# First FFN of a macaron block: last weight chunk summed on VectorE, first gate tile in pieces, four gate products ahead

**Trace summary.** How to read it: one execution, slowest core, us unless ns; L and a number is a source line. 1 busy time by engine, 2 the same in 40 slices (tenths; PEclk the granted TensorE clock), 3 DMA queues, 4 the chain that set the end, 5 groups by cost and what they waited for, 6 DMA issues and landing times.

```text
span 1072.4 us, 16234 instructions
## 1 busy us (share of the span) xinstructions
PE 1048.4 (98%) x5234; PEld 795.8 (74%) x5234; DVE 645.3 (60%) x1331; ACT 553.9 (52%) x1465; POOL 443.1 (41%) x400
## 2 busy tenths in 40 slices
PE   4999999989999999999999999999999999999998
PEld 3444578878888888888888888888888888864443
DVE  6964632477568747756874775687477568753211
ACT  5434124567456646745664674566467456523310
POOL 1433200464636345463544645354464535223320
PEclk9999999999999999999999999999999999999999
DMA  9221043511303222130222213022221205000001
GB/s 375 107 108 59 6 147 87 193 63 38 128 1 79 50 98 66 35 128 1 79 50 99 68 32 128 1 79 51 99 74 26 79 1 184 19 1 0 1 20 59
DMA packets 36646, 78.16 MB, mean 73 GB/s; under 512 B 2112, under 2 KB 27200, under 8 KB 32480
## 3 DMA queue, kind: packets, MB, share of 16 engines
q1 hardware_dynamic: 36576, 77.28, 22.6%
HBM read 66.52 MB, written 10.75 MB: 72 GB/s over the span
## 4 chain that ended last, share of the span: by engine, by line
PE 94%; DVE 3%; ACT 1%; issue 1%; DMA 1%; POOL 0%; DVEq 0%; ACTq 0%
PE bank_u L1198 32%; PE bank_t L1198 20%; PE bank_g L1253 8%; PE bank_d L456 7%; PE bank_g L304 6%; PE bank_u L304 6%; PE bank_d L1198 6%; PE bank_g L751 4%; PE bank_g L1260 3%; PE bank_t L154 1%; DVE q L261 1%; DMA x<-in_x_in 1%; PE bank_u L770 1%; DVE q L267 0%; ACT q L231 0%
## 5 line engine op out<-in xcount | busy, mean ns | idle before, releaser
L1041 POOL TENSOR_TENSOR rot_sin<-rot_sin,rotary_and_mask 128x512 f32<-128x512 f32 x80 | 104.3, 1305 | 154.9 <-ACT rot_sin L1075 154.9
L1154 DVE SCALAR_TENSOR_TENSOR prob<-bank_d,stats,prob 128x128 f32<-128x128 f32 x384 | 105.7, 342 | 52.7 <-PE bank_d L1198 44.9
L1169 DVE SCALAR_TENSOR_TENSOR z<-bank_g,rinv,z 128x128 f32<-128x128 f32 x256 | 72.0, 344 | 59.3 <-POOL rinv L1058 58.4
L1198 PE MATMUL bank_u<-wg_hi,ax_hi 128*128 128x512 f32 x256 | 103.0, 402 | 0.0
L1198 PE MATMUL bank_u<-wo_hi,z_t_hi 128*128 128x512 f32 x256 | 103.0, 402 | 0.0
L1198 PE MATMUL bank_t<-ax_hi,wq_hi 128*128 128x512 f32 x256 | 101.1, 395 | 0.7 <-DVE rot_cos L1138 0.7
L1198 PE MATMUL bank_u<-wg_hi,ax_lo 128*128 128x512 f32 x256 | 100.1, 391 | 0.0
L1198 PE MATMUL bank_u<-wo_hi,z_t_lo 128*128 128x512 f32 x256 | 100.0, 391 | 0.0
L1198 PE MATMUL bank_u<-wg_lo,ax_hi 128*128 128x512 f32 x256 | 99.8, 390 | 0.0
L1198 PE MATMUL bank_t<-ax_hi,wq_lo 128*128 128x512 f32 x256 | 99.7, 390 | 0.0
L1198 PE MATMUL bank_t<-ax_lo,wq_hi 128*128 128x512 f32 x256 | 99.7, 389 | 0.0
(11 more groups left out here) (153 smaller groups left out, 2522.1 us busy)
## 6 DMA issues: line engine op xcount, KB each, us to landing
g_rows<-g_rows_dram SPq DMA_DIRECT2D x32, 512.0 KB, 5.2
raw_qo<-in_w_q SPq DMA_DIRECT2D x8, 1024.0 KB, 8.1
raw_g<-in_w_g SPq DMA_DIRECT2D x8, 1024.0 KB, 4.9
raw_qo<-in_w_o SPq DMA_DIRECT2D x8, 1024.0 KB, 4.9
ternary<-q SPq DMA_DIRECT2D x3, 1408.0 KB, 5.5
q<-ternary SPq DMA_DIRECT2D x3, 1408.0 KB, 8.8
v_by_head<-v_tiles SPq DMA_DIRECT2D x16, 256.0 KB, 2.3
v<-v_by_head SPq DMA_DIRECT2D x8, 512.0 KB, 5.0
```

The source lines that it names most:

```text
L1041: pool.tensor_tensor(rot_b[:, n % 2, :], rot_b[:, n % 2, :], sin, ALU.mult).then_inc(sin_done.sem, 1)
L1154: last = dve.scalar_tensor_tensor(out=p, in0=s_bank[n % 2][:, h * P:(h + 1) * P], scalar=dt(g, 2 * b + kc, h), in1=p, op0=ALU.mult, op1=AL ...
L1169: last = dve.scalar_tensor_tensor(out=zt, in0=y_bank[:, h * D:(h + 1) * D], scalar=rinv[:, n, h:h + 1], in1=zt, op0=ALU.mult, op1=ALU.mult)
L1198: last = pe.matmul(out, a(k)[i], b(k)[j], start=k == k_range[0] and n == 0, stop=k == k_range[-1] and n == 2)
```

**Old kernel.**

- median of 3 runs: 1074.06 us (1072.26 to 1074.92)
- profiled execution, its time / its span: 1074.26 us / 1072.4 us
- TensorE busy: 1048.4 us, 98% of the span
- VectorE busy: 645.3 us, 60%
- ScalarE busy: 553.9 us, 52%
- GpSimd busy: 443.1 us, 41%
- chain that ended last: TensorE 94%, VectorE 3%

**Reference program.**

```python
def _bitlinear(x, w):
    scale = jnp.mean(jnp.abs(w))
    q = jnp.round(jnp.clip(w / (scale + EPS), -1.0, 1.0))
    return x @ (q * scale).T

def ffn(x):                      # w_gate, w_up: 1376 x 512, w_down: 512 x 1376
    return _bitlinear(_bitlinear(x, w_gate) * _bitlinear(x, w_up), w_down)

x = x + 0.5 * ffn(_layernorm(x))         # x: 1024 tokens x 512
x = x + attention(_layernorm(x))
x = x + 0.5 * ffn(_layernorm(x))
```

**Modification.** The last of four chunks of |w| of the gate and the up matrix is summed by VectorE instead of ScalarE; the partial sums are added in PSUM by four accumulated products, and the thresholds read PSUM directly. The first gate tile is made in four pieces of 128 columns, and the first product waits for each piece. TensorE makes four gate products before the first up product (two more PSUM banks hold them), and stays four ahead in the first half; only gate tile 0 is split in two quarters of tokens. Gate tiles 7 to 10 are made in loop steps 1, 2, 4, 5 instead of 1, 3, 5, 7. The loops over the first half are unrolled. The load of the first four token tiles is split into two. The order of the products in the second FFN changes with it.

```diff
+GATE_LEAD = 4
+LATER_GATES = {1: 7, 2: 8, 4: 9, 5: 10}
+ACT_CHUNKS = KT - 1
...
+    def sum_last(self, dve, m, loaded):
+        dve.wait_ge(loaded, 16)
+        c = KT - 1
+        dve.reduce_sum(self.sums[:, m, c:c + 1], self.raw[m][:, c * FP:(c + 1) * FP], AX,
+                       apply_absolute_value=True).then_inc(self.last_summed, 1)
...
     def broadcast_sums(self, pe, m):
-        pe.wait_ge(self.summed[m], KT)
...
+        pe.wait_ge(self.summed[m], KT if m == 2 else ACT_CHUNKS)
+        for c in range(KT):
+            if m < 2 and c == ACT_CHUNKS:
+                pe.wait_ge(self.last_summed, m + 1)
+            last = pe.matmul(self.total[:, m:m + 1], self.ones[:, :], self.sums[:, m, c:c + 1], start=c == 0,
+                             stop=c == KT - 1)
+        last.then_inc(self.sum_bcast, 1)
...
+    def first_tile(self, dve):
+        for k in range(KT):
+            part, raw = self.q[0][:, k, 0:P], self._raw(0)[:, k, 0:P]
+            dve.tensor_scalar(part, raw, self.below[:, 0:1], None, ALU.is_lt).then_inc(self.first_neg, 1)
+            dve.wait_ge(self.first_neg, k + 1)
+            last = dve.scalar_tensor_tensor(out=part, in0=raw, scalar=self.above[:, 0:1], in1=part, op0=ALU.is_gt,
+                                            op1=ALU.subtract)
+            last.then_inc(self.first_q if k < KT - 1 else self.q_done[0].sem, 1)
...
+        pe.wait_ge(norm.lo_done.sem, norm.lo_done.now(0, HEADSTART // 2))
+        product(0, 0, 0, 0, head_gates[0], None, slice(0, HALF // 2), piece)
+        pe.wait_ge(norm.lo_done.sem, norm.lo_done.now(0, HEADSTART))
+        product(0, 0, 0, 0, head_gates[0], self.gate_ready, slice(HALF // 2, HALF))
+        for i in range(1, GATE_LEAD):
+            if self.first and i == GATE_LEAD - 1:
                 self.broadcast_sums(pe, 1)
+            head_gate(i)
         if self.up_free:
             pe.wait_ge(*self.up_free)
-        self.pairs(pe, 0, two, one)
+        for i in range(FT):
+            weights_ready(pe, 1, i)
+            pe.wait_ge(self.prod_ready.sem, self.prod_ready.last(0, i + 1))
+            product(1, 0, i, i, self.up_bank[i % 2], self.up_ready)
+            if i + GATE_LEAD < FT:
+                head_gate(i + GATE_LEAD)
+            if i % 2 and i // 2 + HEADSTART < NT:
+                norm.transpose(pe, i // 2 + HEADSTART, 0, 1)
...
-            if i % 2 == 1 and t < NT and self.first:
-                ternary(0, GATE_AHEAD + i // 2)
+            if self.first and i in LATER_GATES:
+                ternary(0, LATER_GATES[i])
...
-        for t in range(HEADSTART - 2, HEADSTART):
-            norm.lo(dve, t, t)
+        self.sum_last(dve, 0, last_loaded)
+        norm.lo(dve, HEADSTART - 2, HEADSTART - 2)
...
-        ternary(0, (0,))
-        ternary(0, (1, 2))
-        ternary(0, (3, 4))
+        ffn.first_tile(dve)
+        ffn.norm.lo(dve, HEADSTART - 1, HEADSTART - 1)
...
+        for i in range(2, GATE_LEAD):
+            ffn.is_below(dve, 0, i)
+            ffn.is_above(dve, 0, i)
+        ffn.sum_last(dve, 1, w_loaded[1][KT - 1])
         ffn.thresholds(dve, 1)
-        ternary(1, (0,))
-        ternary(0, range(5, GATE_AHEAD))
-        ternary(1, range(1, UP_AHEAD))
-        dve.wait_ge(x_loaded[1], 16)
+        for i in range(UP_AHEAD):
+            ffn.is_below(dve, 1, i)
+            ffn.is_above(dve, 1, i)
+            ffn.is_below(dve, 0, GATE_LEAD + i)
+            ffn.is_above(dve, 0, GATE_LEAD + i)
+        ffn.is_below(dve, 0, GATE_LEAD + UP_AHEAD)
+        ffn.is_above(dve, 0, GATE_LEAD + UP_AHEAD)
+        dve.wait_ge(x_loaded[2], 16)
         ffn.inner_vector(dve)
```

More of the change, by code:

```diff
@@ L212, in __init__ @@
             self.raw = [place(f"raw{m}", [P, KT * FP], F32, RAW + m * MAT) for m in range(3)]
-            self.sums, self.total = sb("sums", [P, 3, KT]), sb("total", [P, 3])
+            self.sums, self.total = sb("sums", [P, 3, KT]), banks["t"][1]
             self.above, self.below, self.mean = sb("above", [P, 3]), sb("below", [P, 3]), sb("mean", [P, 4])
+            self.last_summed, self.first_neg, self.first_q = map(sem, ("last_summed", "first_neg", "first_q"))
             self.summed = [sem(f"summed{m}") for m in range(3)]
@@ L217, in __init__ @@
             self.q_done = [sig(f"q{m}_done") for m in range(3)]
-            self.sum_bcast, self.total_done, self.thresh, self.mean_done = map(
-                sem, ("sum_bcast", "total_done", "thresh", "mean_done"))
+            self.sum_bcast, self.thresh, self.mean_done = map(sem, ("sum_bcast", "thresh", "mean_done"))
     @staticmethod
@@ L232, in sum_magnitudes @@
                        accum_out=self.sums[:, m, ds(c, 1)]).then_inc(self.summed[m], 1)
-    def broadcast_sums(self, pe, m):
-        pe.wait_ge(self.summed[m], KT)
[L236 to L239, removed]
+    def sum_last(self, dve, m, loaded):
[3 more added lines that the diff above has]
+                       apply_absolute_value=True).then_inc(self.last_summed, 1)
+    def broadcast_sums(self, pe, m):
+        pe.wait_ge(self.summed[m], KT if m == 2 else ACT_CHUNKS)
[5 more added lines that the diff above has]
+        last.then_inc(self.sum_bcast, 1)
     def thresholds(self, dve, m):
@@ L243, in thresholds @@
         dve.wait_ge(self.sum_bcast, m + 1)
-        dve.reduce_sum(self.total[:, m:m + 1], self.down_bank[m % 2][:, 0:KT], AX).then_inc(self.total_done, 1)
-        dve.wait_ge(self.total_done, m + 1)
         total = self.total[:, m:m + 1]
@@ L249, in thresholds @@
                           ALU.add).then_inc(self.thresh, 1)
-        dve.tensor_scalar(self.mean[:, m:m + 1], total, 1.0 / n_w, None, ALU.mult).then_inc(self.mean_done, 1)
         dve.wait_ge(self.thresh, 2 * (m + 1))
@@ L264, in is_above @@
     def is_above(self, dve, m, i):
-        dve.wait_ge(self.neg[m].sem, self.neg[m].now(0, i + 1))
+        dve.wait_ge(self.neg[m].sem, self.neg[m].now(0, i + 1 if m else i))
         part = self._part(self.q[m], m, i)
@@ L270, in scales @@
     def scales(self, dve):
-        dve.wait_ge(self.mean_done, 3)
+        dve.tensor_scalar(self.mean[:, 0:3], self.total[:, 0:3], 1.0 / (FF * HID), None,
+                          ALU.mult).then_inc(self.mean_done, 1)
+        dve.wait_ge(self.mean_done, 1)
         dve.tensor_scalar(self.mean[:, 3:4], self.mean[:, 0:1], self.mean[:, 1:2], self.mean[:, 2:3],
                           ALU.mult, ALU.mult).then_inc(self.mean_done, 1)
-        dve.wait_ge(self.mean_done, 4)
+        dve.wait_ge(self.mean_done, 2)
@@ L276, in scales, with pairs @@
         dve.tensor_scalar(self.out_scale[:, :], self.mean[:, 3:4], 0.5 / INNER, None, ALU.mult).then_inc(self.mean_done, 1)
-        dve.wait_ge(self.mean_done, 5)
+        dve.wait_ge(self.mean_done, 3)
     @staticmethod
[L282 to L289, removed]
+    def pairs(eng, body, single):
+        with eng.Fori(0, FT // 2) as p:
+            body(2 * p, FT + 2 * p, (FT % 2, (FT + 1) % 2))
+        for i in range(FT // 2 * 2, FT):
+            single(i, FT + i, (FT + i) % 2)
@@ L291, in inner_tensor @@
     def inner_tensor(self, pe, weights_ready):
         norm = self.norm
[L294 to L301, removed]
+        head_gates = self.gate_bank + self.down_bank
@@ L302, in product @@
+        def product(m, s, i, n, bank, ready, cols=slice(0, HALF), k_ready=None):
             for k in range(KT):
+                if k_ready:
+                    k_ready(k)
                 for part, xs in enumerate((self.x_hi, self.x_lo)):
-                    last = pe.matmul(bank[slot][:, cols], self.q[m][:, k, ds(i * P, P)],
+                    last = pe.matmul(bank[:, cols], self.q[m][:, k, ds(i * P, P)],
                                      xs[:, k, s * HALF + cols.start:s * HALF + cols.stop],
@@ L306, in product @@
                                      start=k + part == 0, stop=k == KT - 1 and part == 1)
-            if quarter != 0:
+            if ready:
                 last.then_inc(ready.sem, 1)
[L312 to L315, removed]
-                self.broadcast_sums(pe, 1)
[L317 to L328, removed]
+        def head_gate(i):
+            weights_ready(pe, 0, i)
+            if i >= GATE_LEAD:
+                pe.wait_ge(self.gate_copied.sem, self.gate_copied.now(0, i - GATE_LEAD + 1))
+            product(0, 0, i, i, head_gates[i % GATE_LEAD], self.gate_ready)
+        def piece(k):
+            if not self.first:
+                return
+            if k < KT - 1:
+                pe.wait_ge(self.first_q, k + 1)
+            else:
+                weights_ready(pe, 0, 0)
@@ L337, in tile @@
         def tile(i, n, slot):
[L338 to L343, removed]
-        norm = self.norm
[L345 to L371, removed]
@@ new lines, in tile, with inner_scalar, copy_gate, hi @@
+            pe.wait_ge(self.gate_copied.sem, self.gate_copied.last(0, n + 1))
+            product(0, 1, i, n, self.gate_bank[slot], self.gate_ready)
```

(99 more changed lines are left out.)

**Outcome.** New time over old: 1.0041, so close to no change.

The changed kernel takes 1078.47 us (median of 6 runs, 1077.56 to 1078.84) against 1074.05 us of the kernel before beside it: ratio 1.0041 with a 95% interval of 1.0031 to 1.0051. It is slower, and lies outside the range. Executions of the kernel before differ by about 2.5 us with TensorE's granted clock: of 31 beside the experiments, 8 were granted 0.999 or 1.000 in their mean and took 1071.9 to 1072.3 us, 23 were granted 0.998 and took 1073.7 to 1075.1 us (the changed kernel had 0.997 in all six).

What follows compares the result with a forecast made beforehand. TensorE bounds the whole kernel, but VectorE's leaving of the first-half loop counts where the change acts. Terms 1.9 - 1.8 - 1.0 + 0.3, about -0.6 us, gave 1073.3 us, 8 times in 10 between 1070.0 and 1076.0.

Steps and rivals of the forecast that it cites:

- VectorE's way to the loop: Ahead of the first-half loop: added sums and tile pieces, less filled waits, make VectorE enter at about 30.3 us, 1.9 us later.
- The price of one sum: VectorE's sum over 1408 columns ahead of the loop: estimated at 1.6 us each, from 0.68 us per 512 columns.
- VectorE's waits of about 2 us: Ahead of the loop: VectorE's idle time of about 2 us gets filled with the added work.
- The first product: TensorE's first gate product, at 18.65 us before: starts about 2 us earlier, worth nothing by itself.
- the gain of 1.8 us inside the loop: First-half loop: two of four gate tiles whose below pass collides with GpSimd move behind the normalization, saving 1.8 us.
- The tail: End of the first-half loop: gate tiles made earlier remove a TensorE wait of 1.4 us, about 1 us net.
- the second FFN loses 0.3 us: Second FFN: may lose 0.3 us, as less work covers its last low parts.
- The strongest way to slower: First-half loop: moved tiles still collide, transposes block TensorE behind VectorE, 1.9 us and more stay, 1077.5 us; slower 0.10.

**Why the prediction was wrong.**

The forecast was no change, 1073.3 us within 1070.0 to 1076.0; measured were 1078.47 us against 1074.05 us.

**The main cause is the front,** the work ahead of VectorE's loop over the first half of the tokens. VectorE paces that half (it makes the ternary tiles of the weights, normalizes tokens and multiplies gate and up), and in the changed kernel it enters the loop at 32.83 instead of 28.35 us. With the front put back nearly as it was, and four gate products ahead and the new order of gate tiles kept, the loop is entered at 27.52 us and the kernel takes 1071.64 us, 6.8 us less than the changed one (ratio to the kernel before 0.9977, 0.9967 to 0.9987). By the profiled spans (1072.4 before, 1076.4 changed, 1070.6 with the old front) the front costs 5.8 us, 5.31 us of it by the later entry. The 1.8 us that are left for the new loop include 0.83 us of earlier entry, since the broadcast of the up sum also stood earlier there.

**The step that failed** is the term for VectorE's way to the loop: "entered at about 30.3 us, 1.9 us later". It was mis-sized at 1.9 where 4.48 us were measured, because I counted VectorE's instructions and took the broadcast of the up sum as there when VectorE wanted it. (The broadcast is TensorE's product that adds the sum of |w| over the partitions; VectorE can't make the thresholds, nor any ternary tile of the up matrix, without it.) It stands in TensorE's queue behind three gate products, of which the first two took 6.38 us, and ends at 26.61 us. In the kernel before VectorE went on to the thresholds of the up matrix at 23.41 us, in the changed one at 26.64 us: 3.23 of the 4.48 us. The other 1.25 us stand behind the thresholds, where five ternary tiles are left to make instead of four. (The price of one sum was right by luck: the row that I named, 0.68 us for 512 columns, gives 1.87 us for 1408 columns and not 1.6; measured were 1.61 us.)

**Waits are not filled, but replaced.** I wrote that VectorE's waits of about 2 us would be filled. Ahead of the first thresholds its idle time, from its first work on x, is 3.42 us (12.09 - 8.67, from 4.55 to 16.64 us) against 2.69 us before (10.43 - 7.74, from 6.41 to 16.84 us). From the first thresholds to the loop it had 0.80 us idle before (11.51 - 10.71) and has 2.15 us after (16.19 - 14.04). The added work there is 3.33 us, and three items account for it: 1.61 us of sum, 2.34 instead of 1.19 us for the first tile in pieces, 0.60 us for a low part of x (what its half-precision copy leaves over) that used to lie ahead of the thresholds. But with the sum of the up matrix given back to ScalarE and the broadcast left in its place the loop was entered at 32.79 us, no earlier: VectorE idled 3.24 us instead. With the broadcast moved ahead of the third gate product it was entered at 31.35 us, with that and ScalarE's sum, one product earlier still, at 29.99 us. The remaining 2.5 us down to 27.52 us belong to the first sum, the pieces, the low part, the load of x, the form of the broadcast and the order of the tiles together; they were not separated by a run. By the traces 1.21 us of them lie ahead of the thresholds of the up matrix (23.80 against 22.59 us) and 1.26 us behind them.

**The first product** starts 0.93 us earlier, not 2 us. The last gate chunk is not there in time: ScalarE's first sum, which waits for the first chunk, starts at 9.16 instead of 8.30 us, and VectorE's sum waits 0.66 us for the last one. So VectorE's sum begins at 14.35 us, and the thresholds come at 16.64 us against 16.84 us. That the split load of x delays the chunk is not shown: ScalarE's first sum started at 8.20 us with x in one piece again, and with x in two pieces at 8.86 to 9.16 us in five profiled executions, but at 8.28 us in a sixth, whose first product then started at 16.86 us. Nor did the head start last. TensorE begins at half speed in both kernels (products of 256 columns start every 0.213 us, later every 0.107 us) and reaches full speed at about 22.4 us before and 22.7 us after, the changed kernel with gaps for the pieces of the first tile in between. In the execution with the first product at 16.86 us the loop was entered no earlier (30.06 us) than in the two others of the same kernel (29.99 and 29.89 us).

**The second step that failed is the gain of 1.8 us inside the loop.** The passes did become shorter: the two moved below passes take 0.47 and 0.48 us instead of 1.38, and GpSimd's low part, which runs beside the slow pass at 38.60 us (from 38.24 to 39.69 us), has ended at 44.47 us when the pass at 44.68 us starts. The slow pass and the two low parts on GpSimd:

```profile
38.60 1.38 DVE L271 TENSOR_SCALAR q<-raw,below_ffn 128x512 f16<-128x512 f32 x1
```

```profile
38.24 1.45 POOL L462 TENSOR_TENSOR inner_lo_ffn<-prod_ffn,inner_hi_ffn 128x512 f16<-128x512 f32 x1 [1.62 <-ACT inner_hi_ffn L383]
...
43.01 1.46 POOL L462 TENSOR_TENSOR inner_lo_ffn<-prod_ffn,inner_hi_ffn 128x512 f16<-128x512 f32 x1 [0.31 <-ACT inner_hi_ffn L383]
```

The Trainium skill, "SBUF — State Buffer", section "Who interferes with whom", says that a tensor-scalar operation of VectorE in a mode with two ports and an operation of GpSimd block one another; the 1.38 and 0.48 us agree. But the loop got no shorter. From its entry to its last low part VectorE took 33.45 us against 33.21 us: its busy time fell from 32.61 to 30.97 us, its idle time rose from 0.60 to 2.48 us. With the old front it was the same (33.53 us, 2.63 us idle), so this is not the front's: VectorE waits for up products, with the old front 1.28 us for the first one, which stands in TensorE's queue behind four gate products, and 0.76 us for a later one.

**What I left out** there is that TensorE pays too. It waits 2.30 us for gate tile 9, and the product behind that wait took 3.12 us, at a granted clock of 0.78 in the mean of that stretch; VectorE then waited 1.22 us for the up product behind it. With 0.28 and 0.38 us at the next ones VectorE's waits come to 1.88 us and eat the 1.8 us that the moved tiles had saved. With the broadcast ahead of the third gate product TensorE waited 2.29 us at the same place and its clock did not fall; the way from loop entry to the second half of the tokens was 1.20 us shorter (35.07 against 36.27 us).

**The tail,** what TensorE still has to do behind VectorE's last low part, **came out as forecast partly by luck.** TensorE has 2.82 us left there to the second half of the tokens instead of 3.83 us, 1.01 us less, where "about 1 us" was forecast. With the sum added by one product of four columns it was 2.15 us, 1.68 us less; in the changed kernel the four products of one column take 0.79 us on TensorE against 0.12 us, right ahead of the second half, and the forecast had no term for them.

The sum, by the traces: the loop is entered 4.48 us later, takes VectorE 0.24 us longer instead of 1.8 us less, its tail is 1.01 us shorter, and the second FFN loses 0.3 us, as forecast: 4.48 + 0.24 - 1.01 + 0.3 = 4.0 us, the difference of the two profiled spans (1076.4 - 1072.4). The strongest way to slower that I named did not happen: the moved tiles no longer collide, and though TensorE waited 1.65 us for a transpose behind VectorE, VectorE did not wait behind that.

**What to carry to other kernels.**

When work moves to the engine that paces a stretch, follow each result it waits for through the queue of the other engine: a small product behind three large ones is as late as they are, and taking the work away again won nothing (32.79 against 32.83 us) until the product was moved. Work taken off that engine is time only if its results come sooner too: 1.64 us less of VectorE's work in the loop became 1.88 us more of idle time. A lead for an engine that doesn't pace the loop buys only what its tail is shortened by; here about 1 us at the end, not the two products gained at the start. And measure the halves of such a change apart: the loop with nearly the old front made the kernel 0.23% faster, the new front with it 0.41% slower.

**What the runs showed of the hardware.**

TensorE's speed behind a short wait was not the same in executions of one kernel. With the up matrix summed by ScalarE and the broadcast of that sum ahead of the second gate product, TensorE stood idle 0.96, 1.37 and 0.96 us ahead of that broadcast in three executions, having begun its products about 5 us earlier, and the next three gate products took 5.20, 6.89 and 7.76 us. Products of 512 columns started every 0.216 us when fast and every 0.427 us when slow, which are the two levels of 2.4 and 1.2 GHz. The Trainium skill, "TensorE: Matmul & The Clock Gate", section "Wait — 56ns, not 53.3ns?", gives 215.7 and 426.7 ns for this; the trace agrees. Two matmuls of the second gate product, in the first and in the third execution:

```profile
23.84 0.38 PE L322 MATMUL bank_g<-xT_lo_ffn,q 128*128 128x512 f16 x1
24.05 0.38 PE L322 MATMUL bank_g<-xT_hi_ffn,q 128*128 128x512 f16 x1
```

```profile
24.07 0.63 PE L322 MATMUL bank_g<-xT_lo_ffn,q 128*128 128x512 f16 x1
24.50 0.63 PE L322 MATMUL bank_g<-xT_hi_ffn,q 128*128 128x512 f16 x1
```

The granted clock of a window doesn't always show it. Windows of the second, then of the third execution (busy us and instructions of TensorE, its weight loads, VectorE, ScalarE and GpSimd, then granted clock, DMA share, GB/s):

```profile
25.00:30.00 5.00, 5.00 (x19) 2.00 (x18) 4.86 (x10) 0.60 (x1) 0.00 (x0) 0.75 0.96 409
```

```profile
22.00:28.00 6.00, 6.00 (x19) 3.24 (x20) 4.60 (x10) 0.99 (x2) 0.00 (x0) 1.00 1.04 441
```

In the third execution the slow products stand in a row with granted clock 1.00; only their spacing tells. The same page of the Trainium skill, section "Seeing it yourself", says that the recorded clock events have been seen to be unreliable; this row agrees, and the spacing decided here. Why the speed differs between executions stays open: no run changed only the idle time ahead of these products.
